# Hot tables as two float32r pieces, a late gram of four samples a matmul, and a new order of the steps

### Which function is being tuned?

```python
e = jnp.stack([tbl_f[ids[:, f]] for f in range(26)], axis=1)      # 512 x 26 x 128
sd = jnp.einsum('bfd,bd->bf', e, dense)
ss = jnp.einsum('bfd,bgd->bfg', e, e)
pairs = ss[:, iu, ju]                                             # triu, k=1
h = concatenate([dense, sd, pairs, dense], axis=1)                # 512 x 607
h = maximum(h @ W_top1 + b_top1, 0)                               # 512
h = maximum(h @ W_top2 + b_top2, 0)                               # 256
y = h @ W_top3                                                    # 1
```

### What does the change do?

The hot tables become two pieces in float32r instead of three in bf16: VectorE masks the upper bits of the table, ScalarE copies that to a float32r tile, VectorE subtracts it from the table for the low piece, and only then compares the one-hot, which is float32r too. A hot table takes 2 x 8 matmuls. The late gram takes four samples in one matmul instead of two. The pads of `vec` are written between the hot steps. The order of the steps after the first two grams is new, the warm-up in front of the last mlp1 is gone, ten warm-up matmuls fill the start, the results are split after two tiles instead of three, and `w2` is loaded after the hot steps, into room that `one_hot` had.

```diff
-FIRST_WARM_UP, LAST_WARM_UP = 4, 4
+FIRST_WARM_UP, FILL = 5, 10
-RESULTS = [(0, TILES - 1), (TILES - 1, TILES)]
+RESULTS = [(0, TILES - 2), (TILES - 2, TILES)]
 ORDER = [
...
-    ("gram", 0), ("gram", 1), ("dense", 0), ("turn", 2, 0), ("turn", 2, 1), ("mlp1", 0), ("turn", 2, 2),
-    ("mlp2", 0), ("dense", 1), ("mlp1", 1), ("turn", 2, 3), ("turn", 2, 4), ("turn", 2, 5), ("gram", 2),
-    ("mlp2", 1), ("dense", 2), ("turn", 3, 0), ("turn", 3, 1), ("mlp1", 2), ("turn", 3, 2), ("mlp2", 2),
+    ("gram", 0), ("gram", 1), ("dense", 0), ("turn", 2, 0), ("turn", 2, 1), ("turn", 2, 2), ("mlp1", 0),
+    ("turn", 2, 3), ("turn", 2, 4), ("mlp2", 0), ("turn", 2, 5), ("dense", 1), ("gram", 2), ("mlp1", 1),
+    ("turn", 3, 0), ("mlp2", 1), ("dense", 2), ("turn", 3, 1), ("mlp3", 0), ("mlp1", 2), ("turn", 3, 2),
     ("turn", 3, 3), ("dense", 3), ("gram", 3), ("turn", 3, 4), ("turn", 3, 5), ("early_pairs",), ("late_gram",),
-    ("mlp3", 0), ("warm",), ("mlp1", 3), ("mlp2", 3), ("mlp3", 1),
+    ("mlp2", 2), ("mlp1", 3), ("mlp2", 3), ("mlp3", 1),
 ]
...
-        one_hot = sb("one_hot", [P, 2, HOT_CHUNKS, BATCH], BF16)
-        rest1 = sb("rest1", [P, 2, HOT_CHUNKS * D], F32)
-        rest2 = sb("rest2", [P, 2, HOT_CHUNKS * D], BF16)
+        high_bits = sb("high_bits", [P, 2, HOT_CHUNKS * D], F32)
+        high = sb("high", [P, 2, HOT_CHUNKS * D], F32R)
+        low = sb("low", [P, 2, HOT_CHUNKS * D], F32R)
+        with nc.sbuf_tensor("one_hot", [P, 2, HOT_CHUNKS, BATCH], F32R) as one_hot:
+            pass
...
             for i in range(N_HOT):
                 if i >= TABLE_RING:
-                    sp.wait_ge(hot_done, i - TABLE_RING + 1)
-                    sp.wait_ge(rest1_ready, i - TABLE_RING + 1)
+                    sp.wait_ge(low_ready, i - TABLE_RING + 1)
...
+            sp.wait_ge(hot_done, N_HOT)
+            sp.dma_start(w2_sb[:, :, :], w2.rearrange("(c p) m -> p c m", p=P)).then_inc(mlp_in, 16)
...
             def hot(i):
-                parts = [high_half(table[:, i % TABLE_RING, :]), high_half(rest1[:, i % 2, :]), rest2[:, i % 2, :]]
-                for n in range(3):
+                for n, (part, ready) in enumerate([(high, high_ready), (low, low_ready)]):
+                    pe.wait_ge(ready, i + 1)
                     for c in range(HOT_CHUNKS):
                         if n == 0:
                             pe.wait_ge(hot_ready, i * HOT_CHUNKS + c + 1)
...
-                for g in range(P // 4):
-                    for half in range(2):
-                        at = gram_first(TILES - 1, 0, half) + 2 * g
-                        mm = pe.matmul(gram_ps[2 * QUAD * half:2 * QUAD * (half + 1), gram_slot(TILES, 0),
-                                               g * 2 * LATE:(g + 1) * 2 * LATE],
-                                       vec[:, at:at + 2, :].rearrange("d b s -> d (b s)"),
-                                       vec[:, at:at + 2, 1 + EARLY:SLOTS], start=True, stop=True)
+                for g in range(P // QUADS):
+                    at = (TILES - 1) * P + g * QUADS
+                    mm = pe.matmul(gram_ps[:, gram_slot(TILES, 0), g * QUADS * LATE:(g + 1) * QUADS * LATE],
+                                   vec[:, at:at + QUADS, :].rearrange("d b s -> d (b s)"),
+                                   vec[:, at:at + QUADS, 1 + EARLY:SLOTS], start=True, stop=True)
...
+            def copy_high(i):
+                act.wait_ge(bits_ready, i + 1)
+                if i >= 2:
+                    act.wait_ge(hot_done, i - 1)
+                act.copy(high[:, i % 2, :], high_bits[:, i % 2, :]).then_inc(high_ready, 1)
...
             def prepare_hot(i):
+                dve.wait_ge(table_in[i], 16)
+                if i >= 2:
+                    dve.wait_ge(hot_done, i - 1)
+                    dve.wait_ge(high_ready, i - 1)
+                    dve.wait_ge(low_ready, i - 1)
+                dve.tensor_scalar(high_bits[:, i % 2, :].bitcast(I32), table[:, i % TABLE_RING, :].bitcast(I32), HIGH_BITS,
+                                  None, ALU.bitwise_and).then_inc(bits_ready, 1)
+                dve.wait_ge(bits_ready, i + 1)
+                dve.tensor_tensor(low[:, i % 2, :], table[:, i % TABLE_RING, :], high_bits[:, i % 2, :], ALU.subtract
+                                  ).then_inc(low_ready, 1)
                 dve.wait_ge(ids_cast, i + 1)
-                if i >= 2:
-                    dve.wait_ge(hot_done, i - 1)
                 for c in range(HOT_CHUNKS):
                     dve.tensor_scalar(one_hot[:, i % 2, c, :], hot_ids_f[:, i, :], float(c), None,
                                       ALU.is_equal).then_inc(hot_ready, 1)
-
-                dve.wait_ge(table_in[i], 16)
-                whole = table[:, i % TABLE_RING, :]
-                dve.tensor_tensor(rest1[:, i % 2, :], whole, high_half(whole), ALU.subtract).then_inc(rest1_ready, 1)
-                dve.wait_ge(rest1_ready, i + 1)
-                whole = rest1[:, i % 2, :]
-                dve.tensor_tensor(rest2[:, i % 2, :], whole, high_half(whole), ALU.subtract).then_inc(rest2_ready, 1)
```

More of the change, by code:

```diff
@@ L30 @@
 F16 = mybir.dt.float16
+F32R = mybir.dt.float32r
 I32 = mybir.dt.int32
@@ L52 @@
 TABLE_RING = 3
+HIGH_BITS = -(1 << 12)
 ROWS_RING = 3
@@ L139, in build @@
         hot_ids_f = sb("hot_ids_f", [P, N_HOT, BATCH], F16)
-        one_hot = sb("one_hot", [P, 2, HOT_CHUNKS, BATCH], BF16)
         table = sb("table", [P, TABLE_RING, HOT_CHUNKS * D], F32)
-        rest1 = sb("rest1", [P, 2, HOT_CHUNKS * D], F32)
-        rest2 = sb("rest2", [P, 2, HOT_CHUNKS * D], BF16)
+        high_bits = sb("high_bits", [P, 2, HOT_CHUNKS * D], F32)
[3 more added lines that the diff above has]
+            pass
         gram_sb = sb("gram_sb", [SIDE, 2, SIDE, P], F32)
+        w2_sb = sb("w2_sb", [P, H1_TILES, H2], F32)
+        beside_gram = sb("beside_gram", [P, 2 * HOT_CHUNKS * BATCH - 2 * SIDE * P - H1_TILES * H2], F32)
         pair = sb("pair", [P, 2, CHUNKS, P], F32)
@@ L150, in build @@
         w1s = w1d[:, 0, :]
-        w2_sb = sb("w2_sb", [P, H1_TILES, H2], F32)
         small = sb("small", [P, H2_TILES + H1_TILES + H2_TILES], F32)
@@ L187, in build @@
         hot_ready = sem("hot_ready")
-        rest1_ready = sem("rest1_ready")
-        rest2_ready = sem("rest2_ready")
+        bits_ready = sem("bits_ready")
+        high_ready = sem("high_ready")
+        low_ready = sem("low_ready")
         hot_done = sem("hot_done")
@@ L274, in late_gram_copy @@
         def late_gram_copy(copy, j):
[L276 to L283, removed]
+            src = gram_ps[QUAD * j:QUAD * j + SIDE, gram_slot(TILES, 0), :]
+            src = src.rearrange("f (g r) -> f r g", r=QUADS * LATE)[:, j * LATE:(j + 1) * LATE, :]
+            return copy(gram_sb[:, (TILES - 1) % 2, EARLY:SIDE, :].rearrange("f r (g b) -> f r g b", b=QUADS)[:, :, :, j], src)
         block = ctx.enter_context(nc.Block())
@@ L304, in _ @@
                     sp.dma_start(w1p[:, :, :], w1_pairs).then_inc(w1p_in, 16)
-                    sp.dma_start(w2_sb[:, :, :], w2.rearrange("(c p) m -> p c m", p=P)).then_inc(mlp_in, 16)
                 if i == 4:
@@ L336, in _, with warm_up @@
         def _(pe):
+            def warm_up(n):
+                for _ in range(n):
+                    pe.matmul(hot_ps[:, 1, :], warm[:, 0:P], warm[:, :], start=True, stop=True)
             def hot(i):
-                pe.wait_ge(table_in[i], 16)
                 if i >= 2:
                     pe.wait_ge(hot_out, i - 1)
-                parts = [high_half(table[:, i % TABLE_RING, :]), high_half(rest1[:, i % 2, :]), rest2[:, i % 2, :]]
-                ready = [None, rest1_ready, rest2_ready]
-                for n in range(3):
-                    high = parts[n].rearrange("p (c d) -> p c d", d=D)
+                for n, (part, ready) in enumerate([(high, high_ready), (low, low_ready)]):
+                    pe.wait_ge(ready, i + 1)
                     for c in range(HOT_CHUNKS):
@@ L349, in hot @@
                             pe.wait_ge(hot_ready, i * HOT_CHUNKS + c + 1)
[L350 to L353, removed]
+                        mm = pe.matmul(hot_ps[:, i % 2, :], part[:, i % 2, c * D:(c + 1) * D], one_hot[:, i % 2, c, :],
+                                       start=(n == 0 and c == 0), stop=(n == 1 and c == HOT_CHUNKS - 1))
                 mm.then_inc(hot_done, 1)
@@ L361, in turn @@
                     pe.wait_ge(ident_in, 16)
-                    pe.wait_ge(ids_cast, N_HOT)
+                    pe.wait_ge(ids_cast, FIRST_SPREADS)
                 pe.wait_ge(rows_in[t][q], 16 * (end - first))
@@ L382, in gram @@
                     pe.wait_ge(dense_set, 1)
-                    pe.wait_ge(pad_set, 1)
+                    pe.wait_ge(pad_set, QUAD - SLOTS + LATE)
                 side = EARLY if t == TILES - 1 else SIDE
@@ L431, in add @@
                                      start=False, stop=(c == CHUNKS - 1), skip_group_check=True)
-                alone = CHUNKS - 1 if t == TILES - 1 else 0
```

(29 more changed lines are left out.)

### Where does the old version spend its time?

How to read it: one execution, slowest core, us unless ns; L and a number is a source line. 1 busy time by engine, 2 the same in 40 slices (tenths; PEclk the granted TensorE clock), 3 DMA queues, 4 the chain that set the end, 5 groups by cost and what they waited for, 6 DMA issues and landing times.

```text
span 123.4 us, 2759 instructions
## 1 busy us (share of the span) xinstructions
PE 110.9 (90%) x1147; PEld 77.1 (62%) x1152; DVE 54.6 (44%) x136; ACT 45.0 (36%) x93; POOL 72.6 (59%) x76
## 2 busy tenths in 40 slices
PE   6999999999978999988996999599549998898983
PEld 1234345545434455448994999499549997862981
DVE  1599958995949094004673030444300147010011
ACT  4799705042334051427662232145202327011021
POOL 0788788887778877777787878787877400000000
PEclk9999999999999999999999999999976999955899
DMA  3993499371626211212144512122432100200000
GB/s 82 347 373 135 135 419 368 104 230 47 215 57 198 61 45 52 62 43 64 48 89 113 119 44 69 43 61 50 96 82 56 50 5 0 39 26 17 0 0 1
DMA packets 7040, 12.48 MB, mean 101 GB/s; under 512 B 2086, under 2 KB 4458, under 8 KB 6900
## 3 DMA queue, kind: packets, MB, share of 16 engines
q1 hardware_dynamic: 4580, 7.49, 19.2%
q0 software_dynamic: 2304, 4.72, 13.9%
q10 hardware_dynamic: 144, 0.10, 0.4%
HBM read 11.42 MB, written 0.00 MB: 92 GB/s over the span
## 4 chain that ended last, share of the span: by engine, by line
PE 76%; DMA 7%; DVE 5%; SPq 5%; issue 3%; ACT 2%; ACTq 0%; DVEq 0%
PE hot_ps L352 34%; PE h_ps L430 13%; PE gram_ps L392 9%; DMA pair<-gram_sb 5%; SPq L257 5%; PE hot_ps L460 5%; PE turn_ps L368 4%; PE gram_ps L405 4%; PE hot_ps L478 2%; DVE gram_sb L271 2%; DMA h_sb<-ids_pick 2%; DVE one_hot L604 2%; PE h_ps L420 1%; PE gram_ps L490 1%; PE hot_ps L495 1%
## 5 line engine op out<-in xcount | busy, mean ns | idle before, releaser
L330 POOL DMA_INDIRECT rows<-tbl,ids_sb x72 | 72.3, 1005 | 24.5 <-issue 21.6
L352 PE MATMUL hot_ps<-one_hot,rest 128*128 128x512 bf16 x126 | 28.8, 379 | 0.2
L352 PEld LDWEIGHTS hot_ps<-one_hot,rest 128*128 128x128 bf16 x128 | 12.6, 98 | 15.4 <-issue 0.5
L430 PE MATMUL h_ps<-pair,w1p 110*128 110x128 f32 (+3 forms) x128 | 17.2, 298 | 4.0 <-DMA pair<-gram_sb 4.0
L430 PEld LDWEIGHTS h_ps<-pair,w1p 110*128 110x128 f32 (+3 forms) x128 | 16.9, 215 | 4.8 <-issue 4.7
L604 DVE TENSOR_SCALAR one_hot<-hot_ids_f 128x512 bf16<-128x512 f16 x64 | 14.8, 302 | 9.4 <-PE hot_ps L352 8.0
L534 ACT COPY vec<-hot_ps 128x512 f32<-128x512 f32 x8 | 8.5, 1062 | 28.6 <-PE hot_ps L352 28.6
L271 DVE COPY gram_sb<-gram_ps 26x208 f32<-26x208 f32 (+1 forms) x32 | 11.7, 364 | 15.9 <-PE gram_ps L392 14.2
L392 PE MATMUL gram_ps<-vec 128*64 128x52 f32 (+1 forms) x512 | 16.5, 225 | 1.3 <-issue 1.3
L392 PEld LDWEIGHTS gram_ps<-vec 128*64 128x64 f32 x512 | 15.8, 138 | 2.3 <-issue 1.7
L352 PE MATMUL hot_ps<-one_hot,table 128*128 128x512 bf16 x62 | 16.3, 410 | 0.1
(11 more groups left out here) (35 smaller groups left out, 52.5 us busy)
## 6 DMA issues: line engine op xcount, KB each, us to landing
table<-tbl SPq DMA_DIRECT2D x8, 512.0 KB, 3.8
rows<-tbl,ids_sb POOLq DMA_INDIRECT x72, 2.8
w1p<-w_pairs SPq DMA_DIRECT2D x1, 1024.0 KB, 6.4
w1d<-w_dense SPq DMA_DIRECT2D x1, 512.0 KB, 7.6
w_sb<-w SPq DMA_DIRECT2D x1, 512.0 KB
dense_sb<-dense_t SPq DMA_DIRECT2D x1, 256.0 KB, 6.8
pair<-gram_sb SPq DMA_DIRECT2D x4, 55.0 KB
pair<-gram_sb SPq DMA_DIRECT2D x4, 52.0 KB
```

Source lines behind the costliest of these rows:

```text
L330: pool.indirect_dma_start(rows[:, t % ROWS_RING, n, :], None, tables[n], bass.IndirectOffsetOnAxis(ids_sb[:, t, n:n + 1].bitcast(U32), 0), ...
L352: mm = pe.matmul(hot_ps[:, i % 2, :], high[:, c, :], one_hot[:, i % 2, c, :], start=(n == 0 and c == 0), stop=(n == 2 and c == HOT_CHUNKS ...
L430: return pe.matmul(h1_tile(m), w1p[0:used, c, m * P:(m + 1) * P], pair[0:used, t % 2, c, :], start=False, stop=(c == CHUNKS - 1), skip_gro ...
```

### How long did it take before?

| | |
|---|---|
| median of 3 runs | 123.88 us (123.29 to 124.71) |
| the profiled execution's own time | 125.26 us |
| its span | 123.4 us |
| PE, DVE, ACT, POOL busy | 90%, 44%, 36%, 59% of the span |
| chain that ended last | PE 76%, DMA 7%, DVE 5%, SPq 5% |
| of it the hot matmuls, L352 | 34% |
| a gather, from issue to landing (median) | 2.8 us |
| first gram starts, last gram of tile 3 (early part) starts | 55.9 us, 99.85 us |

### Did it help?

The edit cost 6.6% of the run time.

| | before | after |
|---|---|---|
| median of the comparison | 124.29 us (123.29 to 126.78, 4 runs) | 132.45 us (130.86 to 132.59, 4 runs) |
| profiled execution, its span | 125.26 us, 123.4 us | 132.59 us, 130.8 us |
| first gram starts | 55.9 us | 59.24 us |
| late gram starts, takes | 105.32, 4.60 us | 106.11, 12.06 us |
| last gather starts | 96.39 us | 99.52 us |

The kernel is slower: the ratio is 1.0656, with a 95% interval of 1.053 to 1.078. Rates are compared at a stated clock.

The account below looks back on a forecast made before the run. Two limits side by side were expected: PE's work, mostly the hot-table product, and POOL's 72 serial gathers. Gains of 4.3, 1.2 and about 2.3 us, less 1.3 us given back, made 6.5 us: 117.4 us, between 114.3 and 121.0.

Parts of the forecast that it names:

- The late gram's term: Late gram: 128 instructions in 4.60 us become 64 with twice the weight columns, estimated 3.4 us, a gain of 1.2.
- the low clock and the larger last result: End of the kernel: 1.3 us given back for a two-tile last result and a TensorE clock that may stay low.
- The start of the late gram: After the last gather's turn and copy: start at about 101 us, not 105.32 us, 4.3 us gained.
- the 0.23 us assumed: Hot stage: a float32r matmul takes as long as a bf16 one, about 0.23 us; PE loses about 14 us of work.
- 2.3 us gained: Behind the late gram: result matmuls and warm-up leave the path, mlp2 of tile 2 fills the wait; about 2.3 us.
- The fear that DVE would need 7.3 us a table: Hot stage: 4-byte one_hot writes, mask and subtraction take DVE some 7.3 us per table; stage ends near 68 us.
- The strongest way to a slower time: Hot stage: float32r at four times bf16's price, 115 us alone, ending near 175 us; chance of slower 0.08.

### Why was the prediction wrong?

The forecast was 117.4 us, a gain of 6.5 us; measured were 132.45 us, and the main cause is the late gram, the products of the last tile's last four gathered tables. With four samples a matmul it took 12.06 us in place of 4.60. With the old late gram put back alone, the changed kernel was 1.7% faster than before (ratio 0.983); with the new late gram alone, the old kernel was 6.0% slower (ratio 1.060), and in its profile 5.1 of the 7.4 us more lie in the late gram and behind it. Two terms of the forecast's sum carry the miss: the late gram took 8.7 us more than the 3.4 us put in for it, and it started 5.1 us later than expected.

**The late gram's term failed.** I took twice the weight columns to cost at most twice the time of an instruction, so that half as many instructions could never be slower, and put in 3.4 us, 53 ns an instruction. At granted clock 1.00 an instruction went from 29 to 105 ns, 3.6 times as long. Two factors of nearly two are in this. One goes with the width: at clock 1.00 a 64-column instruction takes 55 ns where all neighbours use the same half of the output partitions, against 105 ns for 128 columns. That it is the wider weight load, and not the 16 moving columns in place of 8, is argued: with two samples a matmul, 52 moving columns in place of 8 left an instruction at 30 ns. The other factor is shown: in the old late gram the matmuls alternated between two halves of the output partitions and overlapped, 29 ns. With the halves one after the other instead, the late gram of two samples a matmul took 11.19 us, nearly the wide one's time. A 128-column matmul writes both halves, so there is no neighbour on the other half.

The Trainium skill, "TensorE: Matmul & The Clock Gate", section "LDWEIGHTS (loading the stationary operand)", has the load's time grow with the number of weight columns; by its formula, an estimate of 107 ns for 128. This trace agrees at clock 1.00, with 105 ns; at 0.50 the instruction took 205 ns. The Trainium skill, "TensorEngine Tiling (Array Packing)", section "Key Properties", says that different tiles can load and multiply in parallel. The 29 against 55 ns agree.

**The clock took the larger part.** At clock 1.00 throughout, 64 instructions of 105 ns would be 6.7 us and the old 128 of 29 ns 3.7 us. By this estimate from the measured rates, 3.0 of the 7.46 us that the late gram grew by are its shape's and about 4.5 the low clock's. The granted clock fell to 0.50 (1.2 GHz) 1.9 us after the late gram had begun, an instruction then took 205 ns, and the sum was 12.06 us; mlp2 of tile 2, the second layer behind it, took 3.76 us in place of 1.95. Before, the clock fell too, but most of the 3.7 us of work was done by then. In the old kernel with the new late gram alone the clock stayed at 1.00 for some 4 us, and the same 64 instructions took 9.98 us. I had given the low clock and the larger last result 1.3 us together. How much a clock held to the end would give back isn't shown by a run: eight warm-ups between the wide matmuls did not hold it, and more columns held it for the most part but cost as much.

**The start of the late gram was wrong as well.** I expected 101 us, because PE would have its work done and wait for the last gathers; it was 106.11 us, and PE was the late one there: from 73 us on it waited for no rows. The hot stage (the one-hot products) did shrink: a float32r matmul takes 0.25 us at full clock (1.98 us for eight), near the 0.23 us assumed. But PE works through its list in order, and turns (the transposes of gathered rows) whose rows had not landed stood in front of hot steps that were ready: 11.1 us of waiting for rows up to 73 us, 7.5 of them in the hot stage, where the kernel before had none, and in or behind such waits the clock fell, so that the last hot step took 5.5 us in place of 3.9. The gathers themselves were not fixed, as I had assumed: the last one started at 99.52, not 96.39 us. DVE's work beside them has a part in it. With the old late gram the last gather started at 98.83 us; leaving out the compares of six tables brought it to 95.91 us, leaving out their subtraction to 96.95. A gather took 1.09 us beside the 4-byte compares, 0.94 to 1.02 beside the old bf16 ones; beside subtractions some took over 1.5 us in both kernels. With the old late gram on more columns, a better order and warm-ups in the waits, the late gram started at 102.72 us and the kernel took 118.99 us, 4.0% less than before (ratio 0.960, 0.951 to 0.970).

**What was right.** Behind the late gram I counted 2.3 us gained and 1.3 us given back, 1.0 us in all; the traces give about 0.9 us. The sum came out, its parts partly by luck: the low clock on mlp2 of tile 2 alone cost 1.8 us. The fear that DVE would need 7.3 us a table did not come true: mask, subtraction and eight compares took 4.8 us (0.68 + 1.23 + 2.87). In the better order, though, DVE does set the pace of the later hot steps, one every 4.66 us. The strongest way to a slower time named float32r at the price of full f32, four times that of bf16, and it was not that; no row had that price, and in this trace a full f32 matmul of 256 columns took about 0.25 us, little more than a bf16 one of 512. The smaller hot stage seems to have a value, 1.2 to 2.7 us: the old bf16 pieces in that better order, with the same late gram, took 121.69 us (ratio 0.970). Other small differences between those two kernels are in this.

### What carries over to other kernels?

Before merging small matmuls into wider ones, look whether the small ones overlap: the rate at which instructions follow each other, in a window at full clock, tells it. Here two narrow ones side by side took 58 ns, and one of twice the width, for the same samples, 105 ns. Count weight columns, not only instructions, and read the granted clock of the stretch: here, by the estimate above, it moved more time than the shape did. Before crediting a stage with freed engine time, follow the order of that engine to the first step that waits for something else.

### What did the runs show that I had not expected?

- PE was busy without a gap in the late gram, and the granted clock still fell from 1.00 to 0.50 within it, both with 8 columns at 64 wide and with 16 columns at 128 wide; in one run with 8 columns it held to the late gram's end, which then took 3.91 us. With 52 columns at 64 wide it stayed at 1.00 in each of the profiles, and the 128 instructions took 3.95 us, less than the 4.60 us with 8 columns.
- With 104 columns the wide instruction took 167 ns at clock 1.00, against 105 ns with 16, while 52 columns in place of 8 cost the narrow one next to nothing (30 and 29 ns). Why the wide one pays for its columns isn't shown.
- Gathers issued by GpSimd take 0.94 us alone, 1.09 us beside DVE's 4-byte compares and up to 1.66 us beside its subtraction in the hot stage; in the kernel before, up to 1.76 us.
